# A graph network's second layer: nine of 18 groups counted densely instead of eight, with a one-column carry

## The edit

A batch has nine dense and nine gathered groups instead of eight and ten. VectorE may be nine dense groups ahead instead of four. The identity matmul that carries over the counts of the preceding group covers only the first `shared` columns of each window: one, where all windows fit (the path taken by these inputs), and 16 in the fallback. The first stage checks in addition that no group reaches beyond its successor's first node. The number of `sums` buffers in PSUM goes from two to three. The batch loops themselves are not edited.

```diff
-BATCH, DENSE, SPAN = 18, 8, 120
+BATCH, DENSE, SPAN = 18, 9, 120
...
+        top = g.sbuf(ctx, "top", [P, GT], F32)
+        top_turned = g.psum(ctx, "top_turned", [1, GT * P], F32)
...
-            step(nc.vector.tensor_scalar(g.base[:, :], g.base[:, :], float(NODES - WIN), None, ALU.min))
+            step(nc.vector.tensor_scalar(g.base[:, :], g.base[:, :], float(NODES), None, ALU.min))
...
-            step(nc.vector.tensor_reduce(hi[:, :], dst_m[:, :, :], AX.X, ALU.max))
-            step(nc.vector.tensor_tensor(hi[:, :], hi[:, :], g.base[:, :], ALU.subtract))
+            step(nc.vector.tensor_reduce(top[:, :], dst_m[:, :, :], AX.X, ALU.max))
+            step(nc.vector.tensor_tensor(hi[:, :], top[:, :], g.base[:, :], ALU.subtract))
...
+            step(nc.vector.tensor_tensor(checks[:, TILES // 3 * 3:], top_turned[:, 0:GROUPS - 1], base_row[:, 1:GROUPS],
+                                         ALU.subtract))
+            step(nc.vector.tensor_reduce(latest[:, :], checks[:, :], AX.X, ALU.max))
...
                 nc.tensor.transpose(turned[:, t * P:(t + 1) * P], g.base[:, t:t + 1], g.ident[:, :])
+                nc.tensor.transpose(top_turned[:, t * P:(t + 1) * P], top[:, t:t + 1], g.ident[:, :])
...
-def mixed_sum(g, cols, x, acc):
+def mixed_sum(g, cols, x, acc, shared):
...
-    GATHER, PLACES = BATCH - DENSE, 4
+    GATHER, PLACES = BATCH - DENSE, DENSE
...
-        sums = [g.psum(ctx, "sums", [P, WIN], F32) for _ in range(2)]
+        SUMS = 2 if GATHER % 2 == 0 else 3
+        assert GATHER % SUMS == 0
+        sums = [g.psum(ctx, "sums", [P, WIN], F32) for _ in range(SUMS)]
...
-                    ins = nc.tensor.matmul(count[j % 2][:, :], g.ident[:, :], dense[:, :, ds(ahead, WIN)],
-                                           start=False, stop=True)
+                    ins = nc.tensor.matmul(
+                        count[j % 2][:, :].rearrange("p (t w) -> p t w", w=WIN)[:, :, 0:shared], g.ident[:, :],
+                        dense[:, :, ds(ahead, shared)], start=False, stop=True)
...
-            in_windows(g, weigh)
+            in_windows(g, lambda: weigh(WIN), lambda: weigh(1))
```

More of the change, by code:

```diff
@@ L178, in window_bases @@
         zero = g.sbuf(ctx, "zero", [P, 1], F32)
-        late = g.sbuf(ctx, "late", [1, 3, TILES // 3], F32)
+        checks = g.sbuf(ctx, "checks", [1, TILES // 3 * 3 + GROUPS - 1], F32)
+        late = checks[:, 0:TILES // 3 * 3].rearrange("a (j k) -> a j k", j=3)
         latest = g.sbuf(ctx, "latest", [1, 1], F32)
@@ L232, in _ @@
                 step(nc.vector.tensor_tensor(late[:, j, :], g.tile_ends[:, j, :], after[:, :, 0], ALU.subtract))
-            step(nc.vector.tensor_reduce(latest[:, :], late[:, :, :].rearrange("a j k -> a (j k)"), AX.X, ALU.max))
+            step(nc.vector.tensor_tensor(checks[:, TILES // 3 * 3:], top_turned[:, 0:GROUPS - 1], base_row[:, 1:GROUPS],
+                                         ALU.subtract))
+            step(nc.vector.tensor_reduce(latest[:, :], checks[:, :], AX.X, ALU.max))
             step(nc.vector.tensor_scalar(latest[:, :], latest[:, :], 0.0, None, ALU.is_gt))
@@ L242, in _ @@
             step(nc.vector.tensor_scalar(g.wide[:, :], base_row[:, 0:1], 1.0, None, ALU.min))
-            assert step.n == 22
+            assert step.n == 23
         @block.tensor
@@ L2033, in add_sums @@
                 dve.wait_ge(added, i * ADDS + place + 2)
-                nc.vector.tensor_tensor(acc[:, 0, ds(base, WIN)], acc[:, 0, ds(base, WIN)], sums[j % 2][:, :],
+                nc.vector.tensor_tensor(acc[:, 0, ds(base, WIN)], acc[:, 0, ds(base, WIN)], sums[j % SUMS][:, :],
                                         ALU.add).then_inc(added, 1)
@@ L2099, in sum_rows @@
                 for c in range(CHUNKS):
-                    ins = nc.tensor.matmul(sums[j % 2][:, :], rows[:, j, c, :], hot[:, j, c, :],
+                    ins = nc.tensor.matmul(sums[j % SUMS][:, :], rows[:, j, c, :], hot[:, j, c, :],
                                            start=(c == 0), stop=(c == CHUNKS - 1))
@@ L2298, in gnn, with weigh @@
             clear_tiles(g, [weighted[:, :, :].bitcast(U32), g.next_base[:, :].bitcast(U32)])
-            def weigh():
+            def weigh(shared):
                 group_keys(g, cols)
-                mixed_sum(g, cols, hidden[1], weighted)
-            in_windows(g, weigh)
+                mixed_sum(g, cols, hidden[1], weighted, shared)
+            in_windows(g, lambda: weigh(WIN), lambda: weigh(1))
         by_type = g.sbuf(ctx, "by_type", [P, TYPES, NP], F32)
```

## The program it belongs to

```python
def _L2_gnn_ref(x, edge_index, edge_weight, W_neigh, W_self, b_self):
    msg = x[src_idx] @ W_neigh * edge_weight[:, None]
    agg = jax.ops.segment_sum(msg, dst_idx, num_segments=x.shape[0])
    return agg + x @ W_self + b_self
```

## Where the time went without the edit

| | before |
|---|---|
| median of three runs (lowest, highest) | 3717.75 us (3706.87, 3718.02) |
| the profiled execution: its time, its span | 3713.05 us, 3711.3 us |
| TensorE (PE) busy | 2429.8 us, 65% |
| VectorE (DVE) busy | 2179.2 us, 59% |
| GpSimd (POOL) busy | 1866.7 us, 50% |
| ScalarE (ACT) busy | 1477.5 us, 40% |
| mean granted TensorE clock | 0.826 |

### Its profile

The page is one execution under the profiler, slowest core; times in us unless marked ns, Lnnn a source line. Parts: engine busy times, 40 slices in busy tenths (PEclk is TensorE's granted clock), DMA queues, the critical chain, the costliest instruction groups (busy, mean ns, idle before and its releaser), DMA issues. The chain is left out here.

```text
span 3711.3 us, 54273 instructions
## 1 busy us (share of the span) xinstructions
PE 2429.8 (65%) x14721; PEld 1488.4 (40%) x14804; DVE 2179.2 (59%) x7011; ACT 1477.5 (40%) x2008; POOL 1866.7 (50%) x1914
## 2 busy tenths in 40 slices
PE   3988789953664455455445004888886587888767
PEld 1444445531342242143123002666664354444436
DVE  7999754683870591294089327787875543443433
ACT  4965596350129508805920001222211244444421
POOL 2000000000377577677767753777776277777760
PEclk9999889986769759957965556998997599999998
DMA  0100000378451252153133112212121222222211
GB/s 32 72 19 2 12 7 0 80 176 113 117 164 23 67 164 50 24 158 90 13 99 93 24 18 58 53 52 53 53 53 47 62 64 68 66 65 64 69 45 42
DMA packets 221292, 234.86 MB, mean 63 GB/s; under 512 B 139537, under 2 KB 183066, under 8 KB 221018
## 3 DMA queue, kind: packets, MB, share of 16 engines
q1 hardware_dynamic: 161694, 154.77, 14.9%
q0 software_dynamic: 58944, 77.06, 9.5%
q10 hardware_dynamic: 384, 0.00, 0.0%
HBM read 191.85 MB, written 39.85 MB: 62 GB/s over the span
## 5 line engine op out<-in xcount | busy, mean ns | idle before, releaser
L1317 POOL DMA_INDIRECT rows<-ranked_rows,where x800 | 770.1, 963 | 250.6 <-issue 238.6
L1756 POOL DMA_INDIRECT rows<-x,source x507 | 511.3, 1008 | 227.3 <-issue 218.6
L1966 POOL DMA_INDIRECT rows<-x,spot x435 | 420.7, 967 | 177.1 <-issue 128.6
L1547 PE MATMUL keys<-diagonal,marks 128*128 128x128 bf16 x2500 | 320.1, 305 | 252.6 <-DVE found_in L1408 230.9
L1872 PE MATMUL product<-whole,x_part 128*128 128x512 bf16 x1671 | 411.2, 389 | 88.1 <-DVE x_part L784 44.6
L1772 ACT CAST whole<-weighted 128x1600 bf16<-128x1600 uint16 x184 | 276.5, 1524 | 368.0 <-DVE weighted L1785 367.8
L1119 POOL MEMSET a_diag<- 128x8 f32 x1 | 0.1, 105 | 771.0 <-POOLq L115 771.0
L1408 DVE MAX8 found_in<-keys 128x8 f32<-128x768 f32 (+1 forms) x400 | 378.3, 988 | 11.0 <-PE keys L1547 6.0
L1547 PEld LDWEIGHTS keys<-diagonal,marks 128*128 128x128 bf16 x2500 | 231.0, 135 | 342.0 <-DVE found_in L1408 261.1
L965 PE MATMUL acc<-hop_parts,adj 128*128 128x384 bf16 x1875 | 314.3, 332 | 25.7 <-DVE hop_parts L784 25.7
L1521 PE MATMUL rank<-below,minus_half 128*128 128x512 bf16 (+1 forms) x504 | 187.3, 372 | 213.4 <-ACT squares L1569 213.2
(11 more groups left out here) (297 smaller groups left out, 4644.1 us busy)
## 6 DMA issues: line engine op xcount, KB each, us to landing
marks<-edge_marks SPq DMA_DIRECT2D x100, 800.0 KB
edge_marks<-adj SPq DMA_DIRECT2D x25, 800.0 KB, 5.4
rows<-ranked_rows,where POOLq DMA_INDIRECT x800, 2.4
type_codes<-code SPq DMA_DIRECT2D x23, 400.0 KB, 2.4
weighted<-type_codes SPq DMA_DIRECT2D x23, 400.0 KB, 3.2
rows<-x,source POOLq DMA_INDIRECT x507, 2.6
rows<-x,spot POOLq DMA_INDIRECT x435, 2.5
score<-neighbour_scores SPq DMA_DIRECT2D x4, 832.0 KB, 4.6
```

What stands on the lines that cost most here:

```text
L1317: pool.indirect_dma_start(rows[:, h % 2, t, k, :], None, att.ranked[h], bass.IndirectOffsetOnAxis(ap=where[:, h, t, k:k + 1], axis=0))\
L1547: ins = nc.tensor.matmul(keys[p % 2][:, (c - a) * P:(c - a + 1) * P], marks[:, n % RING, c, :], diagonal[:, h % 2, c, :].bitcast(BF16), st ...
L1756: pool.indirect_dma_start(rows[:, k % RING, c, :], None, x, bass.IndirectOffsetOnAxis(ap=cols["source"][:, n, c:c + 1], axis=0))\
L1966: pool.indirect_dma_start(rows[:, j, c, :], None, x, bass.IndirectOffsetOnAxis(ap=spot[:, j, c:c + 1], axis=0))\
```

## Expected

GpSimd's gathers bound the second layer; VectorE would take over at 36.7 us a batch. Loop -12 us, prologue +14, last two batches -6, checks +0.5: net -4 us, predicting 3714 us, range 3699 to 3729.

## Timing with the edit

The edit saved 0.58% of the run time.

| | before | after |
|---|---|---|
| median (lowest, highest) of four executions | 3713.99 us (3706.87, 3718.02) | 3693.48 us (3690.26, 3696.72) |
| ratio to before, 95% interval | | 0.9942 [0.9926, 0.9958] |
| the profiled execution: its time, its span | 3713.05 us, 3711.3 us | 3695.78 us, 3694.1 us |
| `mixed_sum`, from the memset of `zeros` to the last product add | 560.4 us | 544.3 us |
| ... up to batch 0's product add | 54.9 us | 67.9 us |

The kernel before was run once more beside the changed one, hence its new median. The two profiled executions differ by 17.3 us, and `mixed_sum` holds 16.1 us of that. The other 1.1 us of span lies outside it.

The account below looks back on a forecast made before the run.

Parts of the forecast that it names:

- That GpSimd bound the batch before: Second layer: GpSimd's thirty gathers without a gap, 0.965 us busy plus 0.30 us issue each, make the 37.78 us period.
- The other wait that the forecast read from the profile: Batch period before the change: VectorE waits 0.74 us for TensorE, besides 3.07 us, so this is not VectorE's own work.
- That the narrower carry is worth little: Batch loop: TensorE drops seven wide identity matmuls per batch, 0.87 us each, while VectorE becomes the bound.
- its -6 us for the last two batches: TensorE sets the pace: ten identity matmuls at 0.87 us less, one dense group replacing a gathered one; about -6 us.
- That VectorE takes over as the bound: Batch loop: VectorE needs 36.7 us against about 34 us for 27 gathers, so most of GpSimd's saving is lost.
- VectorE's own work per batch: Batch loop: 33.97 us, including 3.52 us of issue, plus 2.76 us gives 36.7 us; twelve periods give -12 us.
- the one-hots that the unedited loop now makes twice: Batch loop: the last gathered group's one-hots are made again, so gathered one-hots stay at ten per batch.
- The prologue: Before the loop: nine dense groups and nine hots instead of four and ten, and a longer batch 0 round; +14 us.
- The way to a slower kernel: TensorE's product ends after VectorE's ninth round at a lower clock; periods stay above 38.5 us, 3733 us; slower 0.17.

## Review

### Why the forecast of no change was wrong

**What the time went by.** The kernel became 0.58% faster [0.42%, 0.74%] because a batch of 18 groups now needs 27 gathers instead of 30 on GpSimd, and VectorE, which takes over as the bound, needs 35.69 us a batch instead of GpSimd's 37.56 us. Over twelve batches that is -22.5 us; the longer prologue gives back 13.0 us, and the last two batches bring 6.6 us. Together -16.1 us in the stage, of the 17.3 us between the two profiled executions.

**That GpSimd bound the batch before: right.** With eight dense and ten gathered groups, four places and two `sums` buffers as before, but the narrow carry and the added checks of the change, the kernel took 3712.57 us, ratio 1.0001 [0.9990, 1.0013] to the one before, and 37.60 us a batch. VectorE's waits for TensorE's product before each product add (mostly 2 to 3 us a batch) looked like a TensorE bound; they were slack behind the gathers. The other wait that the forecast read from the profile, 0.74 us for TensorE behind the product add, was none: TensorE had ended that sum at 2516.46 us, 0.66 us before the add, and VectorE's sequencer spent the time on the add's address. That stretch lasts 1.01 to 1.02 us in every batch before the change. Leaving it out of VectorE's work was right all the same, since without the wait for the product it shrinks to 0.40 to 0.46 us.

**That the narrower carry is worth little: right in kind.** With nine dense groups and the wide carry put back, the kernel took 3691.8 us, no slower than the whole change, and VectorE still did not wait for the product. But the forecast laid most of its -6 us for the last two batches on it, and that reason was wrong though the size fits. The stretch went from 54.8 to 48.1 us with the whole change, to 47.1 us with the wide carry, and only to 54.3 us with the narrow carry and eight dense groups. The forecast had TensorE set the pace there. Before the change it did not yet in batch 13: GpSimd issued 30 gathers without a gap in that period of 37.8 us, and TensorE waited 4.3 us for gathered rows. After the change GpSimd was done with batch 13's rows some 30 us before its product add, and TensorE waited for no rows. TensorE's row sums in that period, before and after:

```profile
L2100 PE MATMUL sums<-hot,rows 128*128 128x16 f32 x62 | 8.7, 265 | 4.3 <-DMA rows<-x,spot 4.3
...
L2111 PE MATMUL sums<-hot,rows 128*128 128x16 f32 x52 | 9.0, 301 | 2.6 <-DVE weighted L2051 2.6
```

So 5.2 of the 6.6 us come in batch 13 (37.8 to 32.6 us), from the fewer gathers; with eight dense groups and the narrow carry it still took 37.8 us. What the narrow carry brings could be told in batch 14 alone, which took 15.5 us, and 17.0 us both before and with the wide carry put back.

**That VectorE takes over as the bound: right.** After the change no product add inside the loop waits. With one more set of three one-hots in mid-batch, 0.59 us of VectorE work, the batch grew from 35.69 to 36.65 us and the kernel took 3705.48 us. The nine batches of twelve that were not also held up by TensorE took 36.4 us in the mean.

**VectorE's own work per batch: the step that failed.** The forecast took its work before as the period less its two waits, 37.78 - 3.07 - 0.74 = 33.97 us, added 2.76 us for the ninth dense group, and had 36.7 us, 1.0 us less than before and -12 us over twelve batches. Measured were 35.69 us and -22.5 us. With -22.5 us in place of -12 us its sum would have been -14 us or 3704 us, still some 10 us above the median. Of these, 3.8 us are the kernel before itself, which had 3717.75 us when the forecast was made and 3713.99 us beside the change; for the rest, the interval of the ratio, -16 to -27 us, and the -17.3 us between the profiled executions are as near as the cause can be followed. Most of the missing 1 us lies at one place, the turn of the loop. From the product add to the second round's sums add, the kernel before took 2525.98 - 2516.11 - 0.74 = 9.13 us without its wait, the one after 8.19 us. (The batch shown took 35.54 us, 1.19 us less than 36.73 us. The other 0.25 us is spread over the later rounds; the forecast overlooked that a batch now has nine sums adds instead of ten, 0.08 us.) Of these 0.94 us:

- 0.67 us is in the loop's first round, 4.37 us before and 3.70 us after. Before, VectorE idles a second time there, 0.4 to 1.0 us, 0.57 us in the mean; after, it does not. This depends on where the loop's code lies. With 188 instructions put into a branch that is never taken, so that the loop starts as far from a multiple of 256 instructions as before the change, the idle stretch came back (0.6 to 1.2 us), the batch took 36.51 us, almost the 36.7 us of the forecast, and the kernel 3699.13 us. With 128 instructions nothing changed (35.70 us a batch). So part of the gain is an accident of code placement and no merit of the change: 12 x 0.82 = 9.8 us by the two profiled loops, 5.7 us by the medians, of executions that were not made side by side and whose intervals overlap (0.9960 [0.9947, 0.9972] against 0.9942 [0.9926, 0.9958]).
- The rest, 0.27 us, is what the stretch between the product add and the first sums add became shorter by. It is not the branch: from there the sequencer does nothing for 2.84 us before and 2.90 us after in the mean, and 1.04 and 1.03 us more pass until the first sums add. But ahead of the branch, behind the last sums add, VectorE's sequencer spent 0.65 us before and 0.21 us after, on five register instructions instead of one. The sums add itself comes later behind the product add, 0.46 us instead of 0.27 us without the wait, which takes 0.19 us of this back.

The Trainium skill, "Runtime: NRT & Kernel Launch", section "Instruction fetch mechanics", says that instructions are fetched ahead in blocks of 256, in order, and that a taken branch to outside the blocks at hand stalls until its target has been fetched. The trace agrees with the stall: VectorE's sequencer does nothing for 2.7 to 3.3 us behind each branch back of a loop of some 364 recorded instructions. It does not agree with the block. Within the loop after the change the packets start 11.4 us apart, and 364 instructions take 32.8 us without the stall, which makes a packet some 126 instructions, an estimate from these two times; and a move by 128 changed neither the stretches nor the period. So by what was measured a block here is about 128 instructions, one packet.

The forecast had also priced the one-hots that the unedited loop now makes twice at their full 0.6 us. Without the repeat a batch took 35.57 us, only 0.12 us less: ahead of the branch back they cost 0.11 us of sequencer time (0.21 us instead of 0.10 us), and the rest ran in the idle time behind it.

**The prologue: right.** Forecast +14 us for nine dense groups and nine hots made ahead instead of four and ten; from the stage's start to batch 0's product add it took 67.9 us instead of 54.9 us, +13.0 us.

**The way to a slower kernel, that TensorE's product ends after VectorE's ninth round: it did not come.** In the batch at 2563 us the last row sum began at 2594.82 us, took 0.75 us, and VectorE began the one-hots that wait for it at 2598.29 us. That leaves some 2.7 us even though TensorE's granted clock was 0.50 from 2567 to 2572 us, in the first rounds. Where VectorE or TensorE had more to do it did begin to show: with the wide carry put back one batch had only 0.5 us left there and VectorE idled 0.4 us before its product add; with one more set of one-hots three batches had 0.2 us left and idled 0.6 us. (The forecast's figure for this case, 3733 us, should be 3735 us by its own terms: twelve times 0.72 us, and +14, -6 and +0.5 us.)

### What to carry to other kernels

When work moves from the bounding engine to another one, price the new bound from its stream, but do not carry its idle "issue" time over as if it were work. The wait behind a loop's branch back hides instructions issued just ahead of it, and a second such wait comes or goes with the place where the loop lies in the code. So a gain of one half per cent should be compared with the same kernel at another code offset, and not at one that is 128 instructions away. A wait for an engine in every round (here VectorE for TensorE) does not make that engine the bound; look for the one whose instructions follow each other without a gap.

### What the runs showed of the hardware

- A wait held VectorE's sequencer back too: behind a product add that had waited, the next sums add came 1.01 to 1.02 us later, in the changed kernel, where none had waited, 0.40 to 0.46 us. The profile puts those 0.74 us down to TensorE, which had ended 0.66 us before the add.
- TensorE's granted clock differed between otherwise like kernels in the last two batches, though the waits ahead of them were alike. Stretches of batch 13 after the change, then with the repeated one-hots removed (busy us of TensorE, its weight load, VectorE, ScalarE and GpSimd; then the granted clock as a share of full speed, the DMA share and GB/s):

```profile
2778.00:2791.00 13.00, 13.00 (x50) 8.63 (x50) 10.11 (x48) 1.61 (x5) 7.89 (x9) 0.50 0.17 44
...
2803.00:2810.00 7.00, 6.34 (x59) 6.24 (x58) 0.20 (x1) 0.79 (x2) 0.00 (x0) 1.00 0.00 0
```

```profile
2770.00:2783.00 13.00, 12.85 (x94) 9.61 (x94) 12.47 (x59) 3.54 (x10) 9.40 (x11) 1.00 0.17 50
```

In both, TensorE had waited some 2.6 us for VectorE at the turn of the loop just before. In the first it then ran at 0.50, the 1.2 GHz level, nine count matmuls in 3.16 us, and the period to batch 13's product add was 32.6 us; in the second at 1.00, 1.68 us, and 27.3 us. That 5 us is larger than the effect of removing the one-hots. Inside the loop of the changed kernel no product add waited at either level.
